# A two-expert routing layer in a decoder kernel: sorted rows kept in one region per expert over several batches of work

### What is the reference?

```python
x = layernorm(x + attn(x, Wq, Wk, Wv))
x = layernorm(x + gated_xattn(x, ctx, ctx, igate, fgate, out_w))   # 8 heads, decay matrix, causal
# mixture of experts
gate_hidden = einsum('nh,erh->ner', x, W_A)                        # E=8 experts, R=64
scores = sqrt(sum(gate_hidden**2, -1))
topk_scores, topk_idx = top_k(scores, 2)
topk_w = softmax(topk_scores)
g  = einsum('ner,efr->nef', gate_hidden, W_B)                      # F=256
up = einsum('nh,efh->nef', x, W_up)
y  = einsum('nef,ehf->neh', silu(g) * up, W_down)
x = layernorm(x + einsum('neh,ne->nh', y, w_full))                 # w_full: 0 outside the two chosen
```

### Which lines change?

The units become 2, 2, 1, 2 and 1 groups. Units 0 to 2 share one span of rows and unit 3 has a second one. In a span each expert has its own region of `xs_d`, which fills over the units; a unit that does not end its span runs only blocks that are already full, and the unit that ends the span (`FLUSH`) runs what is left. The blocks are 8 + 16 + 23 + 23 = 70. New small vector steps (`assign`, `map`) work out which block of which region runs at which turn and where its results lie; results of a span are gathered when the whole span is done. The regions are cleared ahead by larger writes, a block's rows are loaded one block at a time at an address read from SBUF, `hid` has four buffers where it had two, and the small tiles of the third norm have two. In the last unit the product of gate and up on the second half of the hidden width is on GpSimd for three experts instead of eight, and on VectorE for the others. Many waits that another wait implies are left out, and `ORDER` is new for all five queues (not shown below).

```diff
-UNITS = (2, 3, 2, 1)
+UNITS = (2, 2, 1, 2, 1)
+FLUSH = (2, 3)
...
+    SHARED = 3
+    SPAN = [sum(v < u for v in FLUSH) for u in range(LAST)]
+    SPAN_UNITS = [[u for u in range(LAST) if SPAN[u] == s] for s in range(len(FLUSH))]
+    def groups_so_far(u):
+        return sum(UNITS[v] for v in range(u + 1) if SPAN[v] == SPAN[u])
+    BLOCKS = []
+    for u in range(LAST):
+        rows, before = 2 * groups_so_far(u) * N, sum(BLOCKS[v] for v in range(u) if SPAN[v] == SPAN[u])
+        BLOCKS.append((rows + E * 127) // 128 - before if u in FLUSH else (rows // 128 - E + 1 - before) // 4 * 4)
+    BLOCKS.append(0)
     BLOCK0 = [sum(BLOCKS[:u]) for u in range(NU)]
     CHUNKS = [-(-n // CH) for n in BLOCKS]
     CHUNK0 = [sum(CHUNKS[:u]) for u in range(NU)]
     MBLK = max(BLOCKS)
-    KMAX = max(UNITS) * N // 128
+    KMAX = max(groups_so_far(u) for u in FLUSH) * N // 128
+    SPARE = E - 1
+    AFTER_GROUP = {(v, part): (2 * v if v else 0) + part // 4 for v in range(len(FLUSH)) for part in range(E + 1)}
+    YBLOCKS = [sum(BLOCKS[v] for v in vs) for vs in SPAN_UNITS]
...
-    xs_d = [nc.dram_tensor(f"xs_d{i}", [MBLK * 128, D], F32).ap() for i in range(2)]
-    ys_d = [nc.dram_tensor(f"ys_d{i}", [MBLK * 128, D], F32).ap() for i in range(2)]
+    xs_d = [nc.dram_tensor(f"xs_d{i}", [(E * KMAX + SPARE) * 128, D], F32).ap() for i in range(len(FLUSH))]
+    ys_d = [nc.dram_tensor(f"ys_d{i}", [n * 128, D], F32).ap() for i, n in enumerate(YBLOCKS)]
...
-        tanh, silu2, hid = ([hidden_rows[:, 2 * t + i, :] for i in range(2)] for t in range(3))
+        hid = [hidden_rows[:, 4 + i, :] for i in range(4)]
...
+        def clears(v):
+            n = groups_so_far(FLUSH[v]) * N // 128
+            return [(e * KMAX, n) for e in range(E)] + [(E * KMAX, SPARE)]
...
+        def fetch_sum(u):
+            groups = range(FIRST[SPAN_UNITS[SPAN[u]][0]], FIRST[u] + UNITS[u])
+            fetch = {g: [(("gather", g, i), "G") for i in range(G)] for g in groups}
+            steps = fetch[groups[0]]
+            for g in groups:
+                steps = steps + fetch.get(g + 1, []) + [(("combine", g, i), "V") for i in range(G)] + third_norm(g)
+            return steps
...
-                    "e": [(("all " + part, e, f), "T" + ("A" if part == "gate" or f else "") +
-                           ("G" if part == "up" and f else "V")) for e in range(E) for f in range(FB)
+                    "e": [(("all " + part, e, f), "T" + ("AV" if part == "gate" else "AG" if f and e < SHARED else "V")) for e in range(E) for f in range(FB)
                           for part in ("gate", "up")],
...
-                "r": [(("choose",), "V"), (("route",), "T"), (("place",), "V")],
-                "w": [(("score",), "G"), (("weigh",), "V"), (("sexp",), "A"), (("weigh2",), "V")],
+                "r": [(("choose",), "V"), (("route",), "T"), (("place",), "V"), (("assign",), "V")],
+                "w": [(("score",), "G"), (("weigh",), "V"), (("sexp",), "A")] + [(("map",), "V")] * (u in FLUSH),
                 "s": [(("scatter", k), "G") for k in batches],
-                "x": [(("xload", q), "S") for q in chunks] + [(("xT", q), "TA") for q in chunks],
+                "x": [(("xload", k), "S") for k in blocks] + [(("xT", q), "TA") for q in chunks],
                 "b": [(("expert", k), "S") for k in blocks],
                 "g": [(("gu", k), "TAV") for k in blocks],
                 "d": [(("down", k), "TA") for k in blocks],
                 "y": [(("ystore", q), "S") for q in chunks],
-                "f": [(("gather", k), "G") for k in batches] +
-                     [step for i in range(UNITS[u]) for step in
-                      [(("combine", k), "V") for k in range(i * G, i * G + G)] +
-                      [(("stats", i), "V"), (("rstd3", i), "G"), (("finish", i), "A"), (("store", i), "S")]],
+                "f": fetch_sum(u) if u in FLUSH else [],
...
                 if step[0] == "clear":
+                    _, v, part = step
+                    k, n = clears(v)[part]
                     sp.wait_ge(zeros_ready, 1)
-                    for buffer in xs_d:
-                        for k in range(0, MBLK, 4):
-                            n = min(4, MBLK - k)
-                            sp.dma_start(buffer[k * 128:(k + n) * 128, :].rearrange("(k p) d -> p k d", p=128),
-                                         zeros[:, 0:n, :]).then_inc(cleared, 16)
+                    if (v, part) in AFTER_GROUP:
+                        sp.wait_ge(*logits_ps(AFTER_GROUP[v, part]))
+                    sp.dma_start(xs_d[v][k * 128:(k + n) * 128, :].rearrange("(p r) d -> p r d", p=128),
+                                 zeros[:, 0:1, :].to_broadcast([128, n, D])).then_inc(spans_cleared[v], 16)
                 elif step[0] == "xload":
-                    j = CHUNK0[u] + step[1]
-                    src, n = slots_of(j, xs_d)
-                    if step[1] == 0:
+                    k = step[1]
+                    j, i = CHUNK0[u] + k // CH, k % CH
+                    if k == 0:
+                        sp.wait_ge(*routed(u, "blocks"))
                         sp.wait_ge(scattered[u % 2], 32 * sum(members(v) for v in range(u % 2, u + 1, 2)))
-                    if j >= 2:
+                        if u:
+                            sp.wait_ge(scattered[(u - 1) % 2], 32 * sum(members(v) for v in range((u - 1) % 2, u, 2)))
+                    b = sp.value_load(blocks_of[u][0:1, k:k + 1], min_val=0, max_val=E * KMAX + SPARE - 1)
+                    if i == 0 and j >= 2:
                         sp.wait_ge(*xs_ps(j - 2))
-                    sp.dma_start(xs[j % 2][:, 0:n, :], src).then_inc(xs_loaded.of(j), 16)
+                    sp.dma_start(xs[j % 2][:, i:i + 1, :], xs_blocks[SPAN[u]][:, bass.ds(b, 1), :])\
+                        .then_inc(xs_loads[j % 2], 16)
...
-                    k = step[1]
-                    if k == 0:
+                    _, g, i = step
+                    v, k, y = UNIT[g], group_first(g) + i, g % 2 * G + i
+                    if g == FIRST[SPAN_UNITS[SPAN[u]][0]] and i == 0:
                         pool.wait_ge(*ys_stored(CHUNK0[u] + CHUNKS[u] - 1))
                         pool.wait_ge(*ys_stored(CHUNK0[u] + CHUNKS[u] - 2))
-                        if u:
-                            pool.wait_ge(*acc_out(4 * FIRST[u] - 1))
-                    for pos, t in ((pos_lo, yl), (pos_hi, yh)):
-                        pool.indirect_dma_start(t[:, k, :], None, ys_d[u % 2][0:BLOCKS[u] * 128, :],
-                                                bass.IndirectOffsetOnAxis(ap=pos[u % 2][:, k:k + 1], axis=0))\
-                            .then_inc(gathered[k], 16)
+                        pool.wait_ge(*mapped(SPAN[u]))
+                    if g >= 2:
+                        pool.wait_ge(*acc_out((g - 2) * G + i))
+                    elif g == 0 and i == 0:
+                        pool.wait_ge(prep_out, len(NAMES))
+                    for pos, t in ((y_lo, yl), (y_hi, yh)):
+                        pool.indirect_dma_start(t[:, y, :], None, ys_d[SPAN[u]],
+                                                bass.IndirectOffsetOnAxis(ap=pos[v][:, k:k + 1], axis=0))\
+                            .then_inc(gathered[y], 16)
...
                 elif step[0] == "place":
-                    kmax = UNITS[u] * N // 128
+                    before = region[:, 0:E] if u == SPAN_UNITS[SPAN[u]][0] else base[u - 1][:]
...
+                    dve.tensor_tensor(slot[:, 0:m, :], psM[:, E:(m + 1) * E].rearrange("p (m e) -> p m e", e=E),
+                                      before.unsqueeze(1).to_broadcast([S, m, E]), ALU.add).then_inc(routed.sem, 1)
+                    dve.tensor_tensor(base[u][:], psM[:, 0:E], before, ALU.add).then_inc(routed.sem, 1)
+                    dve.wait_ge(*routed(u, "slot"))
...
+                elif step[0] == "assign":
+                    n, kmax = BLOCKS[u], groups_so_far(u) * N // 128
+                    earlier_run = no_blocks if u == SPAN_UNITS[SPAN[u]][0] else kept[u - 1]
+                    dve.wait_ge(*routed(u, "base"))
+                    dve.scalar_tensor_tensor(out=cnt[:], in0=base[u][:], scalar=0.0 if u in FLUSH else 127.0,
+                                             in1=region[:, 0:E], op0=ALU.subtract, op1=ALU.subtract).then_inc(routed.sem, 1)
+                    dve.wait_ge(*routed(u, "cnt"))
...
+                    dve.tensor_tensor(fresh[:], nblk[:], earlier_run[:], ALU.add).then_inc(routed.sem, 1)
+                    dve.wait_ge(*routed(u, "fresh"))
+                    dve.tensor_tensor_scan(ends[:], ones[:, 0:E + 1], fresh[:], 0.0, ALU.mult, ALU.add).then_inc(routed.sem, 1)
+                    dve.wait_ge(*routed(u, "ends"))
...
+                    dve.scalar_tensor_tensor(out=blocks_of[u][:], in0=blocknum[:, 0:n, 0], scalar=lead[u][0:1, 0:1],
+                                             in1=moves[:, 0:n], op0=ALU.add, op1=ALU.add).then_inc(routed.sem, 1)
...
```

(132 more changed lines are left out.)

365 lines of the change are left out of this document (152 added, 213 removed).

### Where does the old version spend its time?

The page is one execution under the profiler, slowest core; times in us unless marked ns, Lnnn a source line. Parts: engine busy times, 40 slices in busy tenths (PEclk is TensorE's granted clock), DMA queues, the critical chain, the costliest instruction groups (busy, mean ns, idle before and its releaser), DMA issues. The chain is left out here.

```text
span 493.8 us, 9063 instructions
## 1 busy us (share of the span) xinstructions
PE 400.6 (81%) x2682; PEld 281.7 (57%) x2706; DVE 357.4 (72%) x1076; ACT 244.1 (49%) x600; POOL 292.0 (59%) x319
## 2 busy tenths in 40 slices
PE   6858869887868879999869987998969889799840
PEld 4735435453434545567748655867857667586530
DVE  1744797798787887988897769988844478875860
ACT  2565464754644655665455635665523533653222
POOL 7241554566398863553588897744582477515771
PEclk9997997999878979999999997999987989899985
DMA  8980101001033012223544542756856757461111
GB/s 196 293 247 1 44 0 44 2 1 44 1 118 106 29 55 65 82 80 124 196 162 145 207 126 96 236 188 228 293 182 228 230 173 261 164 215 33 49 42 43
DMA packets 61361, 62.10 MB, mean 126 GB/s; under 512 B 6640, under 2 KB 49152, under 8 KB 61312
## 3 DMA queue, kind: packets, MB, share of 16 engines
q1 hardware_dynamic: 57728, 54.17, 33.0%
q0 software_dynamic: 3584, 7.35, 5.1%
HBM read 16.34 MB, written 14.88 MB: 63 GB/s over the span
## 5 line engine op out<-in xcount | busy, mean ns | idle before, releaser
L1021 PE MATMUL psG<-xsT,expert_w 128*128 128x128 f32 x616 | 85.9, 287 | 1.0 <-DMA expert_w<-wts 1.0
L1021 PEld LDWEIGHTS psG<-xsT,expert_w 128*128 128x128 f32 x616 | 79.7, 202 | 7.1 <-issue 4.0
L1036 PE MATMUL psT<-expert_w,hidden_rows 128*128 128x128 f32 x308 | 52.8, 296 | 16.4 <-DVE hidden_rows L1618 14.6
L1036 PEld LDWEIGHTS psT<-expert_w,hidden_rows 128*128 128x128 f32 x308 | 43.7, 200 | 38.5 <-DVE hidden_rows L1618 27.6
L709 POOL TENSOR_TENSOR qmask<-x1T,headmask 128x512 f32<-128x512 f32 x32 | 33.7, 1061 | 41.7 <-PE psB L942 29.4
L1145 ACT ACTIVATE decay<-psM 128x512 f32<-128x512 f32 x64 | 38.4, 600 | 36.0 <-PE psM L924 31.8
L718 POOL TENSOR_TENSOR hrstd<-hvar,minushalf 128x16 f32<-128x16 f32 x16 | 46.5, 2907 | 14.8 <-DVE hvar L1381 14.8
L924 PE MATMUL psM<-decay_x,decay_w 128*128 128x512 f32 x64 | 40.8, 638 | 15.0 <-issue 5.8
L1203 ACT ACTIVATE hidden_rows<-psG 128x256 f32<-128x256 f32 x77 | 29.5, 384 | 43.8 <-PE psG L1021 43.2
L1613 DVE SCALAR_TENSOR_TENSOR hidden_rows<-hidden_rows,psG 128x256 f32<-128x256 f32 x77 | 31.9, 414 | 17.6 <-ACT hidden_rows L1203 16.9
L1361 DVE SCALAR_TENSOR_TENSOR cmat<-psB,decay 128x512 f32<-128x512 f32 x52 | 34.5, 685 | 13.5 <-PE psB L942 7.4
(11 more groups left out here) (272 smaller groups left out, 931.2 us busy)
## 6 DMA issues: line engine op xcount, KB each, us to landing
expert_w<-wts SPq DMA_DIRECT2D x77, 384.0 KB, 2.7
chunk_rows<-xs_d SPq DMA_DIRECT2D x17, 256.0 KB
ys_d<-chunk_rows SPq DMA_DIRECT2D x17, 256.0 KB
xs_d<-zeros SPq DMA_DIRECT2D x14, 256.0 KB, 3.9
xin<-in_x SPq DMA_DIRECT2D x8, 256.0 KB, 3.2
cin<-in_ctx SPq DMA_DIRECT2D x8, 256.0 KB, 3.5
out<-y_out SPq DMA_DIRECT2D x8, 256.0 KB, 2.5
chunk_rows<-in_L_ffn_W_down SPq DMA_DIRECT2D x1, 1024.0 KB, 6.9
```

Of the source, the lines that this page charges most:

```text
L1021: ins = pe.matmul(psG[n % 2][:, c0:c0 + S], expert_w[n % AHEAD][:, s * F + f * 128:s * F + (f + 1) * 128], xsT[j % 2][:, i, :], start=True ...
L1036: ins = pe.matmul(psT[:, 0:128], hid[n % 2][:, f * S:(f + 1) * S], expert_w[n % AHEAD][:, 2 * F + f * D:2 * F + (f + 1) * D], start=(f == ...
```

### How long did it take before?

| | |
|---|---|
| time, median of 3 runs | 496.12 us (493.9 to 496.24) |
| the profiled execution | 495.58 us, its span 493.8 us |
| mean granted TensorE clock | 0.926 |
| PE busy | 400.6 us (81%) |
| DVE busy | 357.4 us (72%) |
| POOL busy | 292.0 us (59%) |
| ACT busy | 244.1 us (49%) |
| DMA | 62.10 MB, mean 126 GB/s |

### Faster or slower?

Change in run time: +2.1%.

The change made the kernel slower: 507.52 us (504.25 to 508.79, 4 runs) against 496.18 us for the kernel before, a ratio of 1.0212 with a 95% interval of 1.0163 to 1.0261. On another chip the same comparison gave 1.0218. The profiled execution took 504.25 us, its span 502.5 us. A median is over all runs, while a ratio leaves out those more than 1.5% above the fastest of their kernel, so the two need not agree to the last half per cent.

The account below looks back on a forecast made before the run. The prediction took TensorE, busy 81% of the span, to bound the kernel over most of it. Its terms summed as 496 - 13.8 + 6 - 3 = 485 us, with a range of 475 to 498.

Parts of the forecast that it names:

- A better order may take back waits: TensorE's down products waited 14.6 us for VectorE's product; a better order and four hidden buffers may take some back.
- TensorE bounds the kernel, so seven blocks less are 13.8 us, most of it on the path: On TensorE, from first unit's routing to last group: seven blocks less at 1.97 us each save 13.8 us, mostly on the path.
- VectorE gets about 19 us more, and TensorE idles 6 us for it: Routing on VectorE: 104 more small instructions, about 21 us, net about 19 us more work; TensorE idles 6 us.
- At the end, 3 us less: GpSimd's closing chain of gathers and products: five products off it are 6.4 us, counted as 3 us since VectorE takes them.
- The extra clearing writes fall where the DMA engines are nearly idle: Clearing of the row regions: the added writes fall where DMA engines are nearly idle; no time was added for them.
- The way to the other side: VectorE becomes the bound, its 19 us come in full, late gathers crowd GpSimd: about 500 us; slower given 0.16.

Follow-up runs that it names:

- run 204: Not a run's label: TensorE "had run 204 matmuls" in the first 50 us of one trace of the kernel after, 166 in the other.

### Why was the prediction wrong?

The forecast was 485 us, faster by 11 us; measured was 507.5 us, slower by 2.1%. In what follows "from the first block on" is the stretch of a trace from the start of the first expert block to the end; it is compared because the start of an execution varies with the clock (in two traces of the kernel after, the first block starts at 189.1 and at 195.6 us, and 313.4 and 315.2 us follow).

**The main cause, which the prediction left out.** Each block's rows are now loaded at a block number that SyncE reads from SBUF just ahead of the load. In the queue one such load takes 1.0 to 1.1 us, and the experts' weights, which go through the same queue in order, come late. With this part alone put into the kernel before, it took 516.7 instead of 498.5 us (ratio 1.0347, 1.0237 to 1.0457), 16.3 us more from the first block on, and TensorE waited 18.9 us for weights where it had waited 1.0. With as many loads at fixed addresses it took 498.9 us, as before. In the new code with the old units and order, replacing the block loads by one load per chunk of four blocks at a fixed address gave back 18.5 us from the first block on (323.6 to 305.1). In the kernel after itself the same step gave back 5 to 7 us (308.4 us against 313.4 and 315.2), of the 8.7 us by which its span is longer than before. The prediction counted what each engine computes and looked at the DMA engines' busy share, but never at the time of the queue that issues the loads.

**"A better order may take back waits": the second cause.** The order was taken as neutral or good, and it is not. With the slow loads taken out, the kernel after is still not faster than before: 1.3% slower by the ratio (1.0129, 1.0024 to 1.0233), and by the traces its first block starts 4.8 us later (189.1 against 184.3 us, both begun at a clock of 0.93) and 1.1 us less follows (308.4 against 309.5). Against the new code with quick loads in the old units and order, it loses some 8 us, an estimate: 4.4 us before the first block (189.1 against 184.7 us) and 3.3 us behind it (308.4 against 305.1), despite seven blocks fewer. Two places show in the trace: unit 0's eight blocks are used up at 226 us and no block starts for 28 us, and in that gap TensorE waits 3.95 us for a norm that GpSimd runs only after twelve scatters. How much each of the two explains was not tried. With the slow loads in, the new units and order are on the contrary faster than the old ones (spans of 510.8 against 517.0 us, in two traces that both began with a clock of 0.80), so the two causes do not add up.

**"TensorE bounds the kernel, so seven blocks less are 13.8 us, most of it on the path."** Mis-sized. TensorE's work did shrink by 13.8 us in the three groups of matmuls that make a block (151.5 to 137.7 us). But with 70 instead of 77 blocks and nothing else changed, the kernel before gained only 4.3 us by the ratio (0.9913) and 6.8 us from the first block on (309.5 to 302.7). TensorE was busy for 81% of the span but in an order full of short waits on other engines, and blocks are also what fills those waits: in that stretch its busy time fell by 12.2 us and its idle time rose by 5.4 us.

**"VectorE gets about 19 us more, and TensorE idles 6 us for it."** The count and the price of the routing steps held: 176 where there were 72, and their durations sum to 35.7 us where they summed to 15.3. What was made of them did not. VectorE's busy time rose by 8 us (357.4 to 365.5), not by 19; which of its other steps took less was not followed up. The map of the first span ran from 282.5 to 292.8 us, 10.3 us against 12 forecast, and TensorE waited 1.8 us for the product behind it. With 116 small routing instructions cut, the span was 3.4 us shorter (507.4 against 510.8 us, in traces that began alike), so the term is about 3 us and not 6; the ratios show no gain at all (1.0286 with them cut, 1.0212 and 1.0218 with them in), but the runs of the kernel before that they are taken to had different clocks.

**"At the end, 3 us less."** The size nearly came, the reason is not shown: from the start of the last block to the end of the span were 48.8 us (445.0 to 493.8) and are 46.4 us (456.1 to 502.5). From the start of the last gate or up product it is 48.0 us before and 45.6 us after, but also 46.7 us in the new code with the old units, where all eight products are still on GpSimd, and 46.7 us in the kernel after with one load per chunk. So at least half of the gain has another source than the five products.

**"The extra clearing writes fall where the DMA engines are nearly idle."** It held. In the first 133 us the DMA share went from 0.29 to 0.59, and TensorE ran as many matmuls (640 and 644) in the same 102 to 103 us.

**The way to the other side.** It was put on VectorE becoming the bound, at 500 us. The side came out, but for another reason, and outside the range of 475 to 498 us.

### What carries over to other kernels?

When a change makes a transfer's address depend on data, price it in the queue that issues it, and look at what else waits in that queue: here 1.1 us instead of 0.45 us for each of 70 loads cost 5 to 7 us, about what seven blocks of work less could give. Reading the numbers well ahead, or issuing these loads from another queue, was not tried. Take the value of a piece of work from a run with it left out, not from its busy time: a block of 1.97 us was worth 0.6 to 1.0 us. A unit that releases little work early leaves the following stretch bare, and work that a filler unit no longer covers shows as waits that the old profile did not have. And before two traces are compared, look at the clock in each stretch: two kernels here seemed 14 us apart (503.8 and 489.8 us), of which some 6 us were the clock of the first 50 us.

### What did the runs show of the hardware?

The reading of a number into a register of SyncE, in the kernel before with block loads at numbers read (durations min, median, max in ns):

```profile
L587 SPq TENSOR_LOAD <-block_numbers x77: 263/268/794, 178.8 to 439.8; - x77
L587 SPq FUSED_REGOPS  x77: 152/152/159, 179.1 to 440.1; - x77
L587 SPq SEQ_ASSERT  x77: 18/18/18, 179.3 to 440.3; - x77
```

The read, the address arithmetic and the check of its bounds stand one behind the other ahead of a DMA instruction of 0.34 us, and with the steps between them a load takes 1.04 to 1.12 us. The Trainium skill, "DMA: Bandwidth & Descriptors", section "Latency and other measured facts", gives a floor of about 600 ns for a `tensor_load`. This trace does not agree: the read itself has a median of 268 ns, and 794 ns at most. The measured number decides.

The granted clock of TensorE moves the time of one kernel as much as the effects looked for: the kernel after took 504.25 us at a mean clock of 0.934 and 508.79 us at 0.917. A part can lie at the start. Over the first 50 us the mean granted clock was 0.93 in four of the ten traces and 0.80 in six, of the same kernel too; TensorE had run 204 matmuls by then in one trace of the kernel after and 166 in the other, and the first expert block came 6.5 us later. What decides between the two is not shown.
